# Linear attention: weighted values return to rows by F32 transposes onto the state's product

### What is the reference?

```python
def step(carry, xs):                    # one chunk of rows
    S, z = carry
    qc, kc, vcc = xs
    scores = jnp.einsum('bhid,bhjd->bhij', qc, kc) * mask
    num = jnp.einsum('bhij,bhje->bhie', scores, vcc) + jnp.einsum('bhid,bhde->bhie', qc, S)
    den = scores.sum(-1) + jnp.einsum('bhid,bhd->bhi', qc, z)
    out = num / jnp.clip(den, EPS)[..., None]
    S = S + jnp.einsum('bhjd,bhje->bhde', kc, vcc)
    z = z + kc.sum(2)
```

### What does the change do?

The four products with columns of the identity become four transposes of `valT` in F32, of 128 columns instead of 68. A transpose gives all 32 columns of each head, so the bank of "local" is laid out with 32 columns a head (512 in all) instead of 17, and the state's products write their 17 columns into that layout. In a whole transpose the four stacked heads stay neighbours, so "values" stacks heads 4g to 4g+3 where it stacked heads 2g, 2g+1, 8+2g and 8+2g+1. It walks g as 0, 2, 1, 3, and waits for two of the four `probs` pieces, then for all four, where it waited for one more at each g. VectorE reads the sums with a step of 32.

```diff
-        pick = c["ident"][:, :].rearrange("p (i n) -> p i n", n=VC)[:, :, 0:HE]
...
-                        for g in range(4):
-                            since(pe, s_probs, b * NT * 4 + t * 4 + g + 1)
+                        for n_done, g in enumerate((0, 2, 1, 3)):
+                            if n_done % 2 == 0:
+                                since(pe, s_probs, b * NT * 4 + t * 4 + n_done + 2)
                             for h in range(2):
                                 of = slice(h * CH, (h + 1) * CH)
                                 for i in range(4):
-                                    head = 2 * ((i // 2) * PP + g) + i % 2
-                                    mm = pe.matmul(to[h][VC * i:VC * (i + 1), g * CH:(g + 1) * CH], v1[of, t, head, :],
-                                                   probs[of, g, i, :], start=True, stop=True)
+                                    m, pair, r = g // 2, 2 * (g % 2) + i // 2, i % 2
+                                    mm = pe.matmul(to[h][VC * i:VC * (i + 1), g * CH:(g + 1) * CH], v1[of, t, 4 * g + i, :],
+                                                   probs[of, pair, 2 * m + r, :], start=True, stop=True)
...
-                        def before_chunk(h, first, last):
+                        def before_chunk(h, first):
...
-                                mm = pe.matmul(ps[of, m * HH * HE:(m + 1) * HH * HE],
+                                mm = pe.matmul(ps[of, m * HH * VC:(m + 1) * HH * VC]
+                                               .rearrange("p (h e) -> p h e", e=VC)[:, :, 0:HE],
                                                sq_of[(b - 1) % 2][:, m, t * P + h * CH:t * P + (h + 1) * CH],
-                                               state[(2 * t + h) % 3][:, m, :],
-                                               start=(first and m == 0), stop=last, skip_group_check=last)
+                                               state[(2 * t + h) % 3][:, m, :].rearrange("p (h e) -> p h e", e=HE),
+                                               start=(first and m == 0), stop=True, skip_group_check=not (first and m == 0))
...
                         for g in range(4):
-                            mm = pe.matmul(ps[:, 0:NH * HE].rearrange("p (m g n) -> p m g n", m=KC, g=PP)[:, :, g, :],
-                                           valT[:, g, :], pick.rearrange("p (m r) e -> p m r e", m=KC),
-                                           start=(t == 0 and g == 0), stop=(g == 3))
+                            mm = pe.matmul(ps[:, g * P:(g + 1) * P], valT[:, g, :], c["ident"][:, :],
+                                           start=(t == 0 and g == 0), stop=True, is_transpose=True,
+                                           skip_group_check=(t > 0 or g > 0))
...
-                        heads = ps[:, 0:NH * HE].rearrange("p (h e) -> p h e", e=HE)
+                        heads = ps[:, :].rearrange("p (h e) -> p h e", e=VC)
```

More of the change, by code:

```diff
@@ L1472, in walk @@
                             for h in range(2):
-                                before_chunk(h, True, False)
+                                before_chunk(h, True)
                         since(pe, s_valT, b * 2 * NT + 2 * (t + 1))
                         for g in range(4):
-                            mm = pe.matmul(ps[:, 0:NH * HE].rearrange("p (m g n) -> p m g n", m=KC, g=PP)[:, :, g, :],
-                                           valT[:, g, :], pick.rearrange("p (m r) e -> p m r e", m=KC),
-                                           start=(t == 0 and g == 0), stop=(g == 3))
+                            mm = pe.matmul(ps[:, g * P:(g + 1) * P], valT[:, g, :], c["ident"][:, :],
+                                           start=(t == 0 and g == 0), stop=True, is_transpose=True,
+                                           skip_group_check=(t > 0 or g > 0))
                         if not t:
-                            mm = before_chunk(1, False, True)
+                            mm = before_chunk(1, False)
                     elif what == "gate":
```

### What does the profiler show before the change?

The page is one execution under the profiler, slowest core; times in us unless marked ns, Lnnn a source line. Parts: engine busy times, 40 slices in busy tenths (PEclk is TensorE's granted clock), DMA queues, the critical chain, the costliest instruction groups (busy, mean ns, idle before and its releaser), DMA issues.

```text
span 717.9 us, 24499 instructions
## 1 busy us (share of the span) xinstructions
PE 627.4 (87%) x8898; PEld 527.6 (73%) x8898; DVE 513.5 (72%) x1362; ACT 353.9 (49%) x902; POOL 313.3 (44%) x406
## 2 busy tenths in 40 slices
PE   1998759798699999999779889998899988989995
PEld 0786748686599999999757767777677766777773
DVE  3675629388466666666648887887778877888886
ACT  4453525353444444444445556555565546656442
POOL 1164533627660000000123656655556565565775
PEclk9999979999699999999979999999999999999997
DMA  8128243625443333333340023030230202103110
GB/s 282 60 97 268 96 171 120 236 99 211 135 122 117 115 121 117 115 120 119 112 142 18 17 65 117 18 91 18 63 118 17 90 26 82 33 17 91 33 63 31
DMA packets 60131, 71.52 MB, mean 100 GB/s; under 512 B 7612, under 2 KB 55068, under 8 KB 60028
## 3 DMA queue, kind: packets, MB, share of 16 engines
q1 hardware_dynamic: 50956, 52.61, 22.4%
q0 software_dynamic: 6656, 16.86, 7.1%
q10 hardware_dynamic: 2416, 0.59, 0.4%
HBM read 38.45 MB, written 31.59 MB: 98 GB/s over the span
## 4 chain that ended last, share of the span: by engine, by line
PE 36%; DVE 7%; issue 3%; ACT 3%; another core or an unknown queue 1%; ACTq 0%; POOL 0%; DVEq 0%; POOLq 0%
PE a_ring L1476 4%; PE a_ring L87 4%; PE a_ring L1419 4%; PE a_ring L1432 3%; PE a_ring L88 3%; PE a_ring L89 3%; PE a_ring L1454 3%; PE a_sums L1499 2%; PE a_ring L1442 2%; PE a_ring L1465 2%; PE a_ring L1428 1%; PE a_ring L1483 1%; PE a_ring L1408 1%; PE a_ring L1372 1%
## 5 line engine op out<-in xcount | busy, mean ns | idle before, releaser
L1742 POOL TENSOR_TENSOR tick_a<-lane 128x1 f32<-128x1 f32 x32 | 6.3, 197 | 147.8 <-POOLq L834 145.5
L1745 POOL DMA_INDIRECT yg<-d_grouped_y,from_row x64 | 62.7, 979 | 15.5 <-issue 11.6
L87 PE MATMUL e_up<-wb,xb 128*128 x144 | 53.2, 370 | 0.5 <-issue 0.5
L978 ACT ACTIVATE hb<-e_h 88x256 fp32r<-88x256 f32 x72 | 27.4, 381 | 52.0 <-PE e_h L953 52.0
L1572 ACT ACTIVATE hid<-a_ring,b 64x128 f32<-64x128 f32 x32 | 11.6, 363 | 79.6 <-PE a_ring L1442 61.1
L1010 DVE TENSOR_TENSOR h_sb<-e_up,silu 128x176 f32<-128x176 f32 x72 | 24.6, 342 | 35.8 <-ACT silu L973 35.8
L1555 ACT ACTIVATE with_mem<-a_ring 128x340 f32<-128x340 f32 x128 | 47.0, 451 | 5.3 <-PE a_ring L1400 5.0
L87 PE MATMUL e_y<-wd,hb 88*128 x146 | 48.7, 334 | 1.0 <-DVE hb L1017 1.0
L1770 POOL TENSOR_TENSOR mem_rows<-mem_rows 128x512 f32<-128x512 f32 x16 | 22.7, 1420 | 57.9 <-DVE mem_rows L1722 57.9
L1682 DVE TENSOR_TENSOR probs<-a_ring,causal 128x256 f32<-128x256 f32 x128 | 45.0, 413 | 3.6 <-PE a_ring L1419 3.6
L89 PE MATMUL e_up<-wb,xb 128*128 x144 | 47.1, 327 | 0.0
(11 more groups left out here) (300 smaller groups left out, 2091.5 us busy)
## 6 DMA issues: line engine op xcount, KB each, us to landing
xg<-d_rows SPq DMA_DIRECT2D x77, 128.0 KB, 2.0
d_grouped_y<-y_sb SPq DMA_DIRECT2D x73, 128.0 KB, 1.8
d_base<-xn_in SPq DMA_DIRECT2D x8, 512.0 KB
xn_in<-d_xn SPq DMA_DIRECT2D x4, 1024.0 KB
total<-d_base SPq DMA_DIRECT2D x8, 512.0 KB, 4.0
out<-total SPq DMA_DIRECT2D x7, 512.0 KB, 3.3
mem_rows<-in_w_up SPq DMA_DIRECT2D x4, 704.0 KB
v<-in_x_tok SPq DMA_DIRECT2D x2, 1024.0 KB, 8.2
```

The costliest lines, as they stand in the source:

```text
L87: pe.matmul(out, a[0], b[0], start=start, stop=False)
L978: act.activation(hb[o][0][:, :, :], ps_h[o][0:FC, 0:2 * P].rearrange("p (k n) -> p k n", k=2), ACT.Copy).then_inc(s_hh, 1)
L1745: pool.indirect_dma_start(yg[tile % GATHERS][:, k, :], None, d["grouped_y"], bass.IndirectOffsetOnAxis(ap=c["from"][:, k, tile:tile + 1], ...
```

### How fast was the old version?

| | |
|---|---|
| device time, 3 runs | 690.13 us (688.95 to 691.63) |
| span of the profiled execution | 717.9 us; no device time of its own is listed for it |
| TensorE busy | 627.4 us, 87% of the span |
| VectorE, ScalarE, GpSimd busy | 513.5, 353.9 and 313.3 us |
| granted TensorE clock, mean | 0.964 |
| attention's tiles with "local" | from 377.8 to 704.9 us (first and last start of line 1476) |

### Faster or slower?

About level: a run takes 0.48% less time than it did.

The kernel after takes 688.00 us (median of 20 runs, 686.09 to 692.26); the kernel before, beside it, 691.81 us (20 runs, 687.30 to 699.70). The ratio is 0.9952, 95% interval 0.9936 to 0.9968: 3.3 us less, where 13.4 were forecast. The ratios here, and the 3.3 us, are taken from runs in the fast state alone; the medians of all 20 runs lie 3.8 us apart.

The account below looks back on a forecast made before the run. TensorE was taken to bound attention. Saving 0.45 to 0.60 us in each of 32 tiles gives 14.4 to 19.2 us; four fifths of the middle, 16.8, is 13.4 us off, so 676.7 us, range 670.5 to 685.0.

Parts of the forecast that it names:

- Four F32 transposes of 128 columns cost less than four F32 products of 68, by 0.45 to 0.60 us a tile: In attention's local step: transposes hold the chain 0.44 to 0.59 us, not 1.04; 14.4 to 19.2 us over 32 tiles.
- The new layout, the other stacking of heads and the coarser wait add nothing: In attention's state, values and VectorE reads: little added; masked pieces end at 568.70 us, before values start at 572.12.
- TensorE sets the pace, and about four fifths of the saving reach the end: In attention: TensorE, busy 127.33 of 140 us, paces the chain; of 16.8 us saved, 13.4 reach the end.
- Part of the time turns into waits at batch boundaries: At attention's batch boundaries, TensorE already waits for ScalarE and VectorE; part of the 16.8 us saved becomes such waits.
- The warning that the state's products and added transposes might run as two long instructions: In local: transposes adding onto the products' bank take two instructions, 0.2 us more a tile, 696.5 us; slower by over 0.5%: 0.04.

### Why was the prediction wrong?

The forecast was 676.7 us, 13.4 us off, within 670.5 to 685.0; the kernel took 688.0, 3.3 us off by the ratio. The direction was right and the size was four times too large. **The main cause: the transposes free 0.45 us of TensorE in each tile, but in five of the eight tiles of a batch TensorE then arrives early at a PSUM bank that VectorE or ScalarE still holds. Of 3.60 us saved in a batch of eight tiles, 1.18 us stay (86.56 us with the products, 85.38 us with the transposes, in the third batch), and the last batch, which GpSimd paces, keeps nothing from end to end.** If the first two batches keep as much, three make 3.6 us, beside 3.3 measured. In the same two profiles the first batch differs by 1.6 us (88.9 and 87.3) and the second by 2.6, of which 1.3 us fall to one tile that had a stretch of half the granted clock with the products and none with the transposes.

- *Four F32 transposes of 128 columns cost less than four F32 products of 68, by 0.45 to 0.60 us a tile.* Right, at the lower end: the step held the chain of waits for 0.59 us after, 1.04 us before. With plain products of 128 columns in the new layout it was 1.09 us and the kernel was back at 692.0 us, beside 691.6. So columns hardly matter here (0.05 us for 60 more in each of four), and the number of instructions does: eight took 1.11 us from the first start to the last end, four transposes 0.66 us, and four instructions of the products, with half of them left out, 0.66 us too. The Trainium skill, in "TensorE: Matmul & The Clock Gate", Part 4, reports about 275 ns for a 128x128 transpose in bf16 inside a kernel. The trace after has a median of 273 ns for its F32 transposes, and the trace before 273 ns for one instruction of the products too. In a row they overlap, and four transposes hold the chain for 0.59 us.
- *The new layout, the other stacking of heads and the coarser wait add nothing.* Right, within 2.1 us. Leaving out two of four products in the old layout, which touches none of them, gave 686.5 us, like the change; the plain products in the new layout gave the time before.
- *TensorE sets the pace, and about four fifths of the saving reach the end.* This step failed: of 14.4 us (32 x 0.45), 3.3 us did. The reasoning took TensorE's share of 127.33 in 140 us, and a chain that ran from group to group, as proof that nothing else was near. But the chain from which it was read, 559 to 580 us in the kernel before, also runs through ScalarE, for the exponential and the positive part of projected keys:

```profile
561.32 0.58 ACT elu_e L1547
561.90 0.49 ACT skT L1548
```

  TensorE stood waiting for 6.5 us of a batch's 86.56 with the products, in every tile but the third, and for 8.5 us with the transposes. And the chain names only the releaser that came last. At the end of a batch's seventh tile VectorE's split of the next rows let the scores go at practically the same moment as the products ended: in a trace with the products, the split began at 592.60 us, took about 0.70 us, and scores started at 593.87 us, 0.17 us after the products; with the transposes scores started 1.21 us after the split began where it had been 1.27, and 0.57 us of it TensorE was idle.
- *Part of the time turns into waits at batch boundaries.* Right in kind, too narrow in place and far too small in size: the forecast gave a fifth, 3.4 us, to such waits. Scores take four banks of a ring of seven at once, and their banks come from steps that ended shortly before. They now wait 0.32, 0.23, 0.57 and 0.49 us after the fourth, fifth, seventh and eighth tile of batch 3, 1.61 us together, where with the products they waited once, 0.17 us, after the seventh. In its second tile the transposes of the keys reuse the bank of local, which VectorE frees only after its backlog. TensorE came there 0.46 us sooner and waited 0.46 us longer, 1.60 for 1.14 us. Some 0.5 us more are spread. With plain products in the new layout all these waits were back at their old size, and with half of the products left out the scores waited again. Moving a step of VectorE behind local took the wait of the keys away, and the change was then worth 0.78 us on the first two tiles of a batch instead of 0.39; but a wait of 1.0 us for a masked scores piece followed it, and the kernel's time stayed about as it was (687.1 us, beside 688.0).
- *The last batch was not told apart.* It has no next batch to project, so TensorE has less to do, and GpSimd's loop of 8.4 us a tile ends last. The last batch took 85.7 us with the transposes and 84.9 us with plain products in the same layout. With two additions of GpSimd left out there, the kernel with the transposes took 683.2 us and its last batch 83.1. Even then the transposes did not make it shorter from end to end: against the products with the same relief they saved 1.6 us in its first seven tiles and lost 2.3 us in the last. Of the 2.3 us, 0.6 are a pause of TensorE without a releaser, 0.25 the half granted clock on two transposes, and 1.4 a longer last output transfer. Up to VectorE's last sum the batch was 0.8 us shorter. Why TensorE pauses there and why the transfer was longer stays open; the profile after shows 1.7 us of such pauses in its last tile.
- *The warning that the state's products and added transposes might run as two long instructions.* It did not happen; the transposes onto the open bank show as one instruction each.

The profile before helped to mislead: its execution had a span of 717.9 us where the median time is 691.8 us, and its attention was 7 to 16 us longer than in any of the six later profiles. TensorE's waits in it were longer too: 2.4 us for the split rows in batch 3, where the others show 1.8 or 1.9. The time of a step was the same in all of them; the sum over a stretch was not.

### What carries over to other kernels?

Before a saving per tile is multiplied by the tiles, look at what else each following step waits for, and when that ended: a releaser that came 0.1 us ahead of the last one caps the gain at 0.1 us, and the chain of waits doesn't name it. With PSUM banks in a ring, go through the uses one turn back for every step behind the saving, tile by tile over a whole period of the schedule, and treat a last batch with other work as a kernel of its own. Leaving half of the products out freed the same 0.45 us a tile and gained 4.0 us by its ratio of 0.9942, not the 12.6 that its 28 tiles would give: such a run, made first, tells what engine time is worth, and where it gives little, the rest has to be won at the waits.

### What did the runs show of the hardware?

- An F32 transpose of 128x128 shows as one TensorE instruction, an F32 product as two, and the instructions set the cost: 0.59 us for four transposes, 1.09 us for four products of the same shape. The loads of weights differ less: 140 ns for a transpose, 192 ns for an instruction of a product.
- F32 transposes can add onto a PSUM bank that products with gaps in their columns have opened, at the pace of other transposes: the transposes of `xn` (L1372 before the change) behind values hold the chain for 0.59 us too.
- A wait for a bank is not over when its reader ends: scores started 0.51 us after the `a_xT` operation that released them (586.56 + 0.70, then 587.77 us). In between TensorE's sequencer shows three waiting instructions of 51 ns, from 587.3 to 587.7 us.
- Single profiles differ much more than the medians. Stretches of half the granted clock lie at other places in each, and the span of one profile of the eight was 26 us longer than the kernel's median time.
- The last output transfer, the same in all eight profiles, took 1.69 us from issue to landing in the five without transposes and 2.74, 3.12 and 3.40 us in the three with them. The cause is open.
